# Deeper buffers in FFN2 and a smaller pump after the scale broadcast

**Trace summary.** How to read it: one execution, slowest core, us unless ns; L and a number is a source line. 1 busy time by engine, 2 the same in 40 slices (tenths; PEclk the granted TensorE clock), 3 DMA queues, 4 the chain that set the end, 5 groups by cost and what they waited for, 6 DMA issues and landing times.

```text
span 6725.4 us, 78269 instructions; the slowest of 8 cores (6644.0 to 6725.4 us)
## 1 busy us (share of the span) xinstructions
PE 4120.8 (61%) x24440; PEld 1894.4 (28%) x24440; DVE 3949.9 (59%) x7242; ACT 2082.6 (31%) x2857; POOL 406.1 (6%) x712
## 2 busy tenths in 40 slices
PE   2413657675756566676576467666665656667665
PEld 1101223332322233233233223333322322333232
DVE  2135566796652366598663356578655155669765
ACT  1323333333321233333331233333332233333333
POOL 0111000010000000010000000011000000001000
PEclk7655777787867677778776777777876777878787
DMA  7544222235651122135563122233655022223465
GB/s 199 169 132 153 73 77 82 91 126 164 210 166 66 49 85 85 66 126 158 168 210 103 46 73 93 71 101 120 201 175 183 32 68 76 91 80 126 162 203 169
DMA packets 331400, 810.81 MB, mean 121 GB/s; under 512 B 40304, under 2 KB 40560, under 8 KB 326256
## 3 DMA queue, kind: packets, MB, share of 16 engines
q1 hardware_dynamic: 255024, 545.70, 26.7%
q0 software_dynamic: 75968, 260.09, 10.7%
HBM read 591.72 MB, written 220.20 MB: 121 GB/s over the span
## 4 chain that ended last, share of the span: by engine, by line
DVE 34%; PE 29%; DMA 18%; ACT 11%; issue 6%; DVEq 0%; SPq 0%; ACTq 0%; POOL 0%; POOLq 0%
DMA w2s<-w2q_s 10%; PE ps L507 7%; PE ps L770 5%; PE ps L1011 5%; DVE ctmp L539 4%; DVE ctmp L536 4%; DVE hsf L524 4%; PE ps L703 3%; DVE negb L564 3%; DVE maxb L561 3%; PE ps L652 3%; DMA pstgh<-w2t 2%; PE ps L728 2%; DMA pstgh<-w1t 1%; ACT Pbuf L745 1%
## 5 line engine op out<-in xcount | busy, mean ns | idle before, releaser
L507 PE MATMUL ps<-XQ2T,w1s 128*128 128x512 bf16 x4096 | 1276.0, 467 | 90.2 <-DVE hsf L524 88.9
L1011 PE MATMUL ps<-hq,w2s 128*128 128x512 bf16 x4096 | 978.2, 399 | 184.1 <-DMA w2s<-w2q_s 108.9
L542 ACT ACTIVATE ctmp<-ctmp,convb 128x512 f32<-128x512 f32 x512 | 369.6, 722 | 1014.7 <-DVE ctmp L539 1014.3
L1011 PEld LDWEIGHTS ps<-hq,w2s 128*128 128x128 bf16 x4096 | 403.5, 101 | 755.1 <-issue 424.9
L507 PEld LDWEIGHTS ps<-XQ2T,w1s 128*128 128x128 bf16 x4096 | 417.9, 110 | 642.8 <-issue 445.2
L991 ACT ACTIVATE hq<-qi,noffbc 128x512 bf16<-128x512 int32 x512 | 369.6, 722 | 709.2 <-PE ps L1011 387.8
L495 PE MATMUL ps<-XQ2T,w1s 128*128 128x1 bf16 x4096 | 177.5, 164 | 483.7 <-DVE hsf L516 471.3
L533 ACT ACTIVATE ctmp<-hsf,convw 128x512 f32<-128x512 f32 x512 | 369.5, 722 | 317.0 <-DVE negb L564 235.2
L970 DVE TENSOR_TENSOR qtmp<-hsr,sbc 128x512 f32<-128x512 f32 x512 | 354.3, 692 | 169.2 <-DMA hsr<-hs_s 100.9
L536 DVE SCALAR_TENSOR_TENSOR ctmp<-hsf,convw,ctmp 128x512 f32<-128x512 f32 x512 | 384.6, 751 | 75.6 <-ACT ctmp L533 60.4
L524 DVE TENSOR_TENSOR hsf<-ps,sxinvb 128x512 f32<-128x512 f32 x512 | 354.7, 693 | 117.0 <-PE ps L507 99.4
(11 more groups left out here) (175 smaller groups left out, 4626.6 us busy)
## 6 DMA issues: line engine op xcount, KB each, us to landing
w1s<-w1q_s SPq DMA_DIRECT2D x512, 256.0 KB, 2.7
hs_s<-ctmp POOLq DMA_DIRECT2D x512, 256.0 KB, 2.7
hsr<-hs_s SPq DMA_DIRECT2D x512, 256.0 KB, 4.0
w2s<-w2q_s SPq DMA_DIRECT2D x512, 256.0 KB, 4.0
xstage<-x SPq DMA_DIRECT2D x128, 512.0 KB, 4.1
pstgh<-w1t SPq DMA_DIRECT2D x32, 1024.0 KB, 7.1
pstgh<-w2t POOLq DMA_DIRECT2D x32, 1024.0 KB, 6.5
x_s<-x2buf POOLq DMA_DIRECT2D x64, 512.0 KB, 3.0
```

The costliest lines, as they stand in the source:

```text
L507: Tn(lambda e, cd=cd, stw=stw, t0=t0: e.matmul(ps[:, 3584:4096], stw[:, cd * 128:(cd + 1) * 128], XQ2T[:, cd * XQW + 1 + t0: cd * XQW + 1 ...
L542: g_sil[gc] = Sc(lambda e, ct=ct, c=c: e.activation(ct[:, :], ct[:, :], AF.Silu, bias=convb[:, c:c + 1]), waits=[g_conv[gc]])
L1011: Tn(lambda e, c=c, ce=ce: e.matmul(ps[:, ce * 512:(ce + 1) * 512], w2stage[c % 4][:, ce * 128:(ce + 1) * 128], hqb[c % 3][:, :], start=(c ...
```

**Old kernel.**

- time, median of 2 runs: 6684.9 us (6661.61 to 6708.19)
- profiled execution: time: 6726.99 us
- profiled execution: span of the slowest core (7): 6725.4 us
- spans of the 8 cores: 6644.0 to 6725.4 us
- TensorE matmul busy: 4120.8 us (61%), mean clock 0.742
- VectorE busy: 3949.9 us (59%)
- ScalarE busy: 2082.6 us (31%)
- chain that ended last: VectorE 34%, TensorE 29%, DMA 18%, ScalarE 11%, issue 6%

**Reference program.**

```python
def attn(x):
    Q, K, V = x @ Wq, x @ Wk, x @ Wv
    w = softmax(causal(Q @ K.T / 32))
    return w @ V
def bit_linear(x, w):            # act_quant: 127/max|x| per token, round
    return act_quant(x) @ weight_quant(w).T   # weights to -1, 0, 1 times a mean
def ffn(x):
    h = bit_linear(x, w1)        # 4096 channels
    h = conv_3_taps_over_tokens(h) + b
    return bit_linear(silu(h), w2)
x = layernorm(x + attn(x))
x = layernorm(x + ffn(x))
```

**Modification.** Three buffer rings of FFN2 become one deeper, in memory that was free in this stage: h as loaded (`hsr`) from 3 to 4, the scaled value (`qtmp`) from 2 to 3, the rounded one (`qi32`) from 2 to 3. The waits follow the rings, and the first loads of a block are four instead of three. The rings of the cast value (`hqb`, 3) and of the w2 tiles (`w2stage`, 4) stay. `PUMP_BC` goes from 6 to 2.

```diff
+    hsr.append(AT("hsr3", [128, 512], F32, oF + 31744))
     qtmp = [AT("qtmp0", [128, 512], F32, oF + 6144),
-            AT("qtmp1", [128, 512], F32, oF + 8192)]
+            AT("qtmp1", [128, 512], F32, oF + 8192),
+            AT("qtmp2", [128, 512], F32, oF + 33792)]
     qi32 = [AT("qi32_0", [128, 512], I32, oF + 10240),
-            AT("qi32_1", [128, 512], I32, oF + 12288)]
+            AT("qi32_1", [128, 512], I32, oF + 12288),
+            AT("qi32_2", [128, 512], I32, oF + 35840)]
...
-    PUMP_Q, PUMP_S, PUMP_TILE, PUMP_BC = 1, 4, 6, 6
+    PUMP_Q, PUMP_S, PUMP_TILE, PUMP_BC = 1, 4, 6, 2
...
             def ldh(c):
-                hb = hsr[c % 3]
+                hb = hsr[c % 4]
                 wlh = [t_spill_h[(j, c)]]
-                if (j, c - 3) in t_tt2:
-                    wlh.append(t_tt2[(j, c - 3)])
+                if (j, c - 4) in t_tt2:
+                    wlh.append(t_tt2[(j, c - 4)])
                 elif j > 0:
-                    wlh.append(t_tt2[(j - 1, NH - 3 + c)])
+                    wlh.append(t_tt2[(j - 1, NH - 4 + c)])
...
             def f2_tt(c):
                 whq = [tv_sbc, t_ldh[(j, c)]]
-                if (j, c - 2) in t_i322:
-                    whq.append(t_i322[(j, c - 2)])
+                if (j, c - 3) in t_i322:
+                    whq.append(t_i322[(j, c - 3)])
...
             def f2_i32(c):
                 w = [t_sm2[(j, c)]]
-                if (j, c - 2) in t_hq:
-                    w.append(t_hq[(j, c - 2)])
+                if (j, c - 3) in t_hq:
+                    w.append(t_hq[(j, c - 3)])
...
-            for cp in range(3):
+            for cp in range(4):
                 ldh(cp)
             for c in range(NH + 1):
                 if c < NH:
                     f2_tt(c)
                     f2_magic(c)
-                    if c + 3 < NH:
-                        ldh(c + 3)
+                    if c + 4 < NH:
+                        ldh(c + 4)
                 if c >= 1:
                     f2_i32(c - 1)
                     f2_cast(c - 1)
                     f2_mm(c - 1)
```

More of the change, by code:

```diff
@@ L234, in build_program @@
     sbc = AT("sbc", [128, 512], F32, oF + 28672)
-    assert oF + 31744 <= region_end_a
+    assert oF + 37888 <= region_end_a
     oV = oL + 32768 if NT * D * 2 >= 32768 else region_end_a
@@ L967, in f2_tt @@
                 whq = [tv_sbc, t_ldh[(j, c)]]
-                if (j, c - 2) in t_i322:
-                    whq.append(t_i322[(j, c - 2)])
+                if (j, c - 3) in t_i322:
+                    whq.append(t_i322[(j, c - 3)])
                 t_tt2[(j, c)] = Vc(lambda e, c=c: e.tensor_tensor(
-                    qtmp[c % 2][:, :], hsr[c % 3][:, :], sbc[:, :],
+                    qtmp[c % 3][:, :], hsr[c % 4][:, :], sbc[:, :],
                     OP.mult), waits=whq)
@@ L975, in f2_magic @@
                 t_sm2[(j, c)] = Vc(lambda e, c=c: e.tensor_scalar(
-                    qtmp[c % 2][:, :], qtmp[c % 2][:, :], MAGIC, None, OP.add),
+                    qtmp[c % 3][:, :], qtmp[c % 3][:, :], MAGIC, None, OP.add),
                     waits=[t_tt2[(j, c)]])
@@ L980, in f2_i32 @@
                 w = [t_sm2[(j, c)]]
-                if (j, c - 2) in t_hq:
-                    w.append(t_hq[(j, c - 2)])
+                if (j, c - 3) in t_hq:
+                    w.append(t_hq[(j, c - 3)])
                 t_i322[(j, c)] = Vc(lambda e, c=c: e.tensor_scalar(
-                    qi32[c % 2][:, :], qtmp[c % 2][:, :], -MAGIC, CFIX,
+                    qi32[c % 3][:, :], qtmp[c % 3][:, :], -MAGIC, CFIX,
                     OP.add, OP.add), waits=w)
@@ L991, in f2_cast @@
                 t_hq[(j, c)] = Sc(lambda e, c=c: e.activation(
-                    hqb[c % 3][:, :], qi32[c % 2][:, :], AF.Identity,
+                    hqb[c % 3][:, :], qi32[c % 3][:, :], AF.Identity,
                     bias=noffbc[:, 0:1]), waits=w)
```

**Effect.** The edit hardly moved the run time (-0.37%).

| | before | after |
|---|---|---|
| time, median | 6685.2 us (42 runs) | 6656.36 us (43 runs) |
| ratio after / before | | 0.9963, 95% interval 0.9949 to 0.9977 |
| profiled execution: span of the slowest core | 6725.4 us (core 7) | 6677.1 us (core 1) |
| TensorE matmul busy | 4120.8 us | 4092.9 us |
| VectorE busy | 3949.9 us | 3949.0 us |

The ratio says that the change makes the kernel faster by 0.37%, or 0.0037 x 6685 = 25 us; the interval is 15 to 34 us. Forecast were 11 us.

What follows compares the result with a forecast made beforehand. It took FFN2 to be held by w2 tiles arriving over four shared DMA lanes, and boundaries and drain to be paced by VectorE. Terms -16 and +5 gave -11 us on 6685: 6674 us, range 6640 to 6705.

Steps and rivals of the forecast that it cites:

- 16 us gained by the deeper buffers: FFN2: one more h tile arrives between blocks, saving a quarter of 4.0 us, about 1 us per block, 16 blocks.
- 5 us lost by the smaller pump: FFN1: six chunks per sequence move from slab boundaries to the drain, costing 1.3 us per sequence, 5 us in four.
- no idle time is filled that was empty before: Slab boundaries and drain: both paced by the same VectorE evacuation and convolution, 245 of 270 us busy in the drain.
- moving chunks as such brings nothing: FFN1 chunks, boundaries to drain: no gain from the move, 4.0 us each before and 4.22 us after.
- the deeper rings remove neither a load nor a lane: FFN2: a fourth h buffer, third qtmp and third qi32 leave loads and lanes as they were; w2 issue order stays.
- four lanes hold FFN2: FFN2: TensorE idles 108.9 us for w2 tiles, as w2 and h loads share four DMA lanes, 4.0 us per load.

**Why the prediction was right on the time and wrong on the cause.**

**The time.** Forecast were 6674 us, 11 less, with the time held between 6640 and 6705 and a change within 2% at 95%. Measured were 6656 us at the median, and 25 us less by the ratio. That it held is luck and a wide range: the sum was made of two terms that were each wrong, 16 us gained by the deeper buffers of the second feed-forward product (FFN2) and 5 us lost by the smaller pump. The runs show some 3 to 7 us gained by the first and 16.5 us gained by the second. (Spans below are medians over the dies whose mean granted clock was 0.757 or more.)

**The main cause: a chunk that no longer waits for the broadcast it doesn't need.** The prediction had six chunks of the first product (FFN1) per sequence run later than before and priced them at 4.0 us where they were, at the slab boundaries, and at 4.22 us where they go, which gave a loss. It held that "no idle time is filled that was empty before". That step failed. It counted chunks and didn't ask which chunk stands first in the queue at a boundary. PUMP_BC is the number of chunks taken from the queue right after a slab's scale broadcast. With 6 the queue runs dry in each slab, so the first chunk behind a broadcast is one that the broadcast itself releases, and TensorE waits 1.01 us for it, 12 times in all. With PUMP_BC 2 older chunks are left and TensorE waits 4 times. PUMP_BC 2 alone brought the median span from 6651.2 to 6634.7 us, 16.5 us less; the same kernel with that wait put back, and every chunk in the same place, took 6652.8 us beside 6653.8 us for the kernel before. So the wait, with what it brings about, is the whole of the pump's gain as far as these runs can tell, and at two thirds of 25 us the main cause of the result.

**How a wait of 1 us costs 2.** The eight waits that went are 8 us in the rows (12.1 to 4.0). The gain is 16. While the broadcast is made TensorE has little to do, and its granted clock is at the lower of the two levels, 1.2 GHz (0.50). At a boundary behind a third slab, eight matmuls of the first chunk took 3.57 us with the wait and 3.03 us without. The Trainium skill, TensorE: Matmul & The Clock Gate (What's actually happening), says that the array is throttled by default and activity releases it; the trace agrees, as the clock rose from 0.50 some 2.8 us after the last broadcast matmul where chunks followed at once, and 9.6 us after it with the wait put back (medians behind the third slab). From the broadcast to the next slab it was 6.0 us without the wait and 8.9 us with it: 2.9 us per sequence. Behind the fourth slab the clock rose at 4.7 and 4.8 us, the same with and without, and there the wait cost 0.7 us. The two places make 3.6 us per sequence, or 14 us of the 16; what the late clock costs apart from the wait itself wasn't isolated.

**The price per chunk.** That moving chunks as such brings nothing was right, but not for the reason given. Eight chunks leave the boundaries; four of them go into the third and fourth slabs, and four into the drain (64 to 68). The prediction charged six of them the price of the drain. Measured with the wait put back, attention with its chunks and the drain took 4017 us, against 4018 us in the kernel before, so the move itself costs nothing near 5 us.

**The rings of FFN2.** That the deeper rings remove neither a load nor a lane was right; the sync queue's waits for its four lanes stayed (360.0 and 373.7 us). The term "a quarter of 4.0 us, about 1 us per block, 16 us" was mis-sized. With both loads running a chunk takes 2.0 us, but once the h loads of a block have ended TensorE's own pace of 1.7 us takes over, so a tile fetched ahead can bring only the difference. With eight h buffers instead of three and nothing else changed the fast end of a block began five chunks sooner and the 16 blocks fell from 1025.1 to 998 us: 27 / 80 = 0.34 us per tile and block, a third of the term. For one tile that is 5 us in all. The rings as changed brought 7.1 us alone, and 2.8 us on top of the smaller pump (6634.7 us with PUMP_BC 2 alone and 6631.9 us for the kernel after, from other executions). With the two rings behind the h buffers deeper and the h ring at three, the spans were 8.8 us shorter and the blocks unchanged, so which ring brings the gain stays open.

**The lanes.** That four lanes hold FFN2 was half right. With eight lanes and everything else as before the kernel took 6599.9 us, 51 us less, twice what the whole change brought, and the loads landed in 4.1 to 4.5 us instead of 3.8 to 4.0. The Trainium skill, DMA: Bandwidth & Descriptors (Anatomy of one DMA), gives a fixed cost of about 2.0 us per DMA, most of it completion, for DMAs that GpSimd issues. These loads are issued by SyncE, and no run here separates a fixed cost; the traces show only that the landing time hardly rose when twice as many loads were allowed. What kept it short of TensorE's pace seems to be the ring of three h buffers: the sync queue's wait for their release rose from 491.1 to 800.2 us. Eight lanes with deeper rings wasn't tried.

**What to carry to other kernels.**

A queue of filler work has a value beyond its volume: keep at least one item in it that depends only on old results, so that the engine has something to start in the gap behind a serial chain. Here a wait of 1 us just where TensorE resumed cost up to 2.9 us, and its clock came back later too. When a change moves work, ask which item now stands first at each gap and what it waits for; a row of 12.1 us in 6700, by its count of 12 and 4, pointed to the cause of the gain. And before deepening a ring, look for the cap on transfers under way, and price a tile fetched ahead by the difference to the next limit's pace.

**What the runs showed that was not expected.**

- Eight removed waits of 1.01 us gained 16 us, and with them put back the gain was gone (6652.8 us beside 6653.8 us for the kernel before).
- The same wait of 1.01 us cost 2.9 us behind the third slab, where the clock came back 9.6 instead of 2.8 us after the broadcast, and 0.7 us behind the fourth, where it came back at 4.8 and 4.7 us.
- With eight lanes instead of four, 256 KB loads landed in 4.1 to 4.5 us instead of 3.8 to 4.0, and the middle of a block moved 278 instead of 260 GB/s; the limit was the number allowed under way and not the DMA engines' busy share of 0.87.
